# Turning the next batch's maxima ahead of the values of step 4 and the queries' projection, in a two-layer attention and mixture-of-experts kernel

## What was changed

The turn of the maxima of batch b+1 moves on TensorE from behind the projection of the queries of b+2 to the front of the values of step 4. Its instructions, their waits and the orders of all other engines are as before. In the last two batches nothing is projected at this place; in the last one nothing is turned.

```diff
@@ -2475,11 +2475,11 @@
                         query_turn(b + 2)
                     if n == 5 and not later(b):
                         floor_rows()
+                if within(b + 1):
+                    turn_maxima(b + 1)
                 values(b, par, 4)
                 if within(b + 2):
                     project_queries(b + 2, par)
-                if within(b + 1):
-                    turn_maxima(b + 1)
                 values(b, par, 5)
                 if not within(b + 1):
                     first_hidden()
```

## What the kernel has to compute

```python
q = _heads(query @ Wq.T + bq)
k = _heads(key @ Wk.T + bk)
v = _heads(value @ Wv.T + bv)
scores = jnp.einsum('bhqd,bhkd->bhqk', q, k) / np.sqrt(D_HEAD).astype(np.float32)
local = jnp.abs(idx[:, None] - idx[None, :]) <= WINDOW // 2
scores = jnp.where(local[None, None, :, :], scores, -jnp.inf)
attn = jax.nn.softmax(scores, axis=-1)
ctx = jnp.einsum('bhqk,bhkd->bhqd', attn, v)
return ctx @ Wo.T + bo
```

## The kernel as it stood

| | |
|---|---|
| median of 3 runs | 1030.86 us (1029.36 to 1034.56) |
| profiled execution, its own time | 1032.15 us |
| its span | 1030.4 us |
| mean granted TensorE clock | 0.847 of full speed |
| TensorE matmul busy | 785.1 us (76%) |
| VectorE busy | 723.0 us (70%) |
| GpSimd busy | 509.2 us (49%) |
| ScalarE busy | 488.0 us (47%) |
| chain that ended last | PE 52%, DVE 26%, issue 8%, POOL 6%, ACT 4% |

### One profiled run, no edit

One profiled execution on the slowest core, in us unless ns is written; L12 is line 12 of the kernel. 1 busy time (PEld: TensorE's weight loads), 2 busy tenths in 40 slices (PEclk: granted clock), 3 DMA queues, 4 the chain that ended last, 5 costly groups with the idle time before them and its releaser, 6 DMA issues.

```text
span 1030.4 us, 22111 instructions
## 1 busy us (share of the span) xinstructions
PE 785.1 (76%) x7596; PEld 567.6 (55%) x7597; DVE 723.0 (70%) x1567; ACT 488.0 (47%) x772; POOL 509.2 (49%) x485
## 2 busy tenths in 40 slices
PE   4277287799899999513878678686876799999995
PEld 3134165677777777301555445453544457678884
DVE  6985788755555555667788786787877566757774
ACT  4577754455555555422745354453554523224332
POOL 4767517566676663468565383644112332306631
PEclk9568559999999999755899586686878699999998
DMA  7164405475555559554222021111000001112210
GB/s 267 45 207 138 138 11 155 135 248 171 167 162 173 171 156 152 194 171 140 76 68 59 26 67 42 57 50 34 2 1 32 32 1 42 63 46 82 80 52 22
DMA packets 50871, 101.34 MB, mean 98 GB/s; under 512 B 8112, under 2 KB 30640, under 8 KB 50672
## 3 DMA queue, kind: packets, MB, share of 16 engines
q0 software_dynamic: 16416, 44.85, 16.3%
q1 hardware_dynamic: 34384, 55.52, 16.2%
HBM read 70.72 MB, written 29.62 MB: 97 GB/s over the span
## 4 chain that ended last, share of the span: by engine, by line
PE 52%; DVE 26%; issue 8%; POOL 6%; ACT 4%; DMA 2%; SPq 0%; DVEq 0%; ACTq 0%; POOLq 0%
PE ps L1966 13%; PE ps L1967 12%; PE ps L1968 12%; DVE X L1662 4%; PE ps L2092 3%; POOL HT L666 3%; PE ps L2117 3%; DVE ew_raw L1638 3%; DVE nm L1598 2%; PE ps L2260 2%; DVE shift L1677 1%; PE ps L2228 1%; DVE stats L1139 1%; PE ps L2250 1%; PE ps L2074 1%
## 5 line engine op out<-in xcount | busy, mean ns | idle before, releaser
L653 POOL DMA_INDIRECT HT<-h_rows,decs x160 | 157.1, 982 | 119.6 <-PE ps L2092 58.0
L666 POOL DMA_INDIRECT HT<-y_rows,slot_of x128 | 135.6, 1059 | 121.3 <-DVE X L1662 64.9
L1503 DVE SCALAR_TENSOR_TENSOR prod<-ps,act_s 128x256 f32<-128x256 f32 x80 | 33.9, 424 | 103.1 <-ACT act_s L939 102.9
L933 ACT ACTIVATE stage<-ps 128x1024 f16<-128x1024 f16 x80 | 81.7, 1022 | 43.5 <-PE ps L2092 41.7
L1966 PE MATMUL ps<-big,stage 128*128 x320 | 87.9, 275 | 0.2 <-issue 0.2
L1967 PE MATMUL ps<-big,stage 128*128 x320 | 87.7, 274 | 0.0
L1968 PE MATMUL ps<-big,stage 128*128 x320 | 87.7, 274 | 0.0
L1044 ACT ACTIVATE TM<-ps 128x768 f32<-128x768 f32 x64 | 51.6, 807 | 69.0 <-PE ps L2260 68.4
L1966 PE MATMUL ps<-big 128*128 128x256 f16 x240 | 69.6, 290 | 11.2 <-DVE big L1270 9.7
L1966 PE MATMUL ps<-big,H_hi 128*128 (+1 forms) x272 | 74.2, 273 | 4.0 <-DVE H_lo L1796 2.5
L1598 DVE TENSOR_REDUCE nm<-ps 128x4 f32<-128x768 f32 x64 | 60.9, 951 | 22.9 <-PE ps L2233 22.6
(11 more groups left out here) (413 smaller groups left out, 2487.1 us busy)
## 6 DMA issues: line engine op xcount, KB each, us to landing
y_rows<-HT SPq DMA_DIRECT2D x80, 256.0 KB
ew_raw<-in_wexp SPq DMA_DIRECT2D x14, 384.0 KB, 3.5
qa<-in_wexp SPq DMA_DIRECT2D x13, 384.0 KB, 3.4
TM<-in_wrest SPq DMA_DIRECT2D x9, 480.0 KB, 3.9
pc_raw<-in_wexp SPq DMA_DIRECT2D x7, 384.0 KB, 3.6
HT<-h_rows,decs POOLq DMA_INDIRECT x160
ew_raw<-in_wrest SPq DMA_DIRECT2D x5, 480.0 KB, 4.0
TM<-in_ctx SPq DMA_DIRECT2D x4, 512.0 KB, 8.6
```

The costliest lines, as they stand in the source:

```text
L653: nc.gpsimd.indirect_dma_start(out=G[:, s % BODY, 2 * D * j:2 * D * j + 2 * D], out_offset=None, in_=h_rows, in_offset=bass.IndirectOffset ...
L666: nc.gpsimd.indirect_dma_start(out=Z[:, (g // 2) * TOP_K + k, :], out_offset=None, in_=y_rows, in_offset=bass.IndirectOffsetOnAxis(ap=slot ...
L933: nc.scalar.activation(gT[:, q % 2, :], ps16[q % 2], ACT.Copy).then_inc(gt_done, 1)
```

## Expected

TensorE and VectorE stall each other at each batch's end; of about 1.4 us freed, projection, cast and L1583 leave 0.3 to 0.4. Five to six times 0.3 is 1.5 to 2 us of 1030.86: 1029.0 us, range 1025.0 to 1031.5.

## On the chip

New time over old: 0.9953, so close to no change.

The changed kernel took 1027.35 us (median of 20 runs, 1024.78 to 1035.19), the kernel before 1033.77 us beside it (20 runs, 1029.36 to 1039.06). The ratio is 0.9953, with a 95% interval of 0.9934 to 0.9972: about 4.9 us faster. The profiled execution took 1025.15 us.

What follows compares the result with a forecast made beforehand.

Steps and rivals of the forecast that it cites:

- the turn fits into the idle time ahead of the values of step 4: Ahead of values 4, TensorE idles 2.29 us until the reductions of L1623; the turn fits there and should delay nothing.
- VectorE works under the projection: At each batch's end, VectorE, idle 4.14 us before, copies nmT and makes low halves 6 and 7 during the projection.
- TensorE's waits of 0.99 and 0.30 us inside the values go: TensorE's waits for the low halves of steps 6 and 7 go; with the turn's 0.13 us, about 1.4 us earlier.
- the cast of the queries moves 0.13 us ahead: Behind the projection, ScalarE's cast, ending at 585.65, moves only 0.13 us ahead; L1583 then starts at about 585.55.
- The start of the first score rows that the prediction derives: Score rows 0 start when L1583 ends, near 586.8, and not at 587.34, their start in the chain.
- the time won comes back as a wait for the queries: TensorE gets to score rows 0 about 1.4 us earlier, but they need queries through the cast and L1583.
- 0.3 to 0.4 us a batch: Gain surviving at score rows 0 in batches 0 to 5, less on the first: 1.5 to 2 us in all.
- The strongest case named for a slower kernel: Some 12 keys' matmuls in 5 batches at 0.21, not 0.11 us: 6 us, 1035 us; slower by over 0.5%: chance 0.04.

Runs made afterwards that it cites:

- the kernel with the keys moved: Changed kernel with the first half of the keys' projection (12 matmuls) ahead of score rows 0, not behind: 1023.41 us, ratio 0.9894 to the kernel before.

## Review

### Why the prediction was right in direction and range, and too small in size

The prediction was 1029.0 us in a range of 1025.0 to 1031.5, with a gain of 1.5 to 2 us. Measured were 1027.35 us, and a gain of 0.47%, 4.9 us. Direction and range held; the size was missed by more than half. That 1029.0 us lies so near is in part luck: the base of the sum, the 1030.86 us of three runs, was 2.9 us under the 1033.77 us that twenty runs gave, and the gain was about 3 us too small.

**The main cause.** With the turn moved, VectorE works under the projection and no longer stalls there, and TensorE's matmuls in the attention ran more of the time at its full clock, while its idle time only moved. The stretch of five batches that the change acts on goes from VectorE's combination of the queries (L1583) at the end of batch 0 to that at the end of batch 5. Two profiles, of the kernel before and of its twin with a redundant wait on VectorE, show 218.3 and 218.6 us for it, and two of the changed kernel 211.8 and 210.4 us: 7.3 us less on average. TensorE's idle time in that stretch is 49.1 and 48.3 us in the first pair and 48.8 and 49.4 in the second; its busy time falls from 169.2 and 170.3 us to 163.0 and 161.0. Summed over the pieces between two changes of the granted clock, 79.0 and 82.1 us of the busy time before lie at half clock and 90.1 and 88.1 at full; after the change it is 69.8 and 65.8 us at half and 93.3 and 95.2 at full. Work that moves from half to full clock takes half the time, so the 12.8 us less at half account for about 6.4 us of the 7.7 us less of busy time. Behind the stretch, up to the last copy of the maxima, the changed kernel gives back 3.1 us (37.5 and 35.1 against 32.8 and 33.6 us, with a granted clock of 0.63 and 0.75 against 0.91 and 0.79), and gains 0.9 us in what is left (235.2 and 233.7 against 236.9 and 233.8 us). Ahead of the stretch the changed pair is 0.6 us longer, by the spread of batch 0 told below. That sums to 7.3 - 3.1 + 0.9 - 0.6, about 4.6 us, the difference of the four spans; the runs measured 4.9 and, in a second set, 4.8 (0.46% of 1033.64).

This is TensorE's book, and it has a limit. In VectorE's, the busy time is the same (172.8 and 173.0 us before, 173.2 and 173.5 after) and the idle time falls from 45.5 and 45.6 us to 38.6 and 36.9. In two other kernels in which VectorE has work under the projection (only its copy moved behind the low halves; the turn put between the values of step 4 and the projection), TensorE's matmuls took still less, 156.9 and 158.2 us, but its idle time grew to 54.7 and 53.3 us, and the stretch was 211.5 us in both. So a better clock alone did not bring the stretch under 210 us; what holds it there is not settled.

**How the clock comes into it.** Windows of the kernel before, end of batch 2 (granted clock is the third number from the end):

```profile
610.00:627.00 17.00, 11.45 (x88) 6.87 (x89) 10.71 (x17) 5.27 (x8) 9.11 (x7) 0.50 0.13 38
627.00:630.00 3.00, 1.71 (x52) 1.48 (x51) 2.75 (x6) 2.62 (x5) 0.00 (x0) 1.00 0.00 0
630.00:637.00 7.00, 7.00 (x49) 3.74 (x46) 5.41 (x12) 0.82 (x2) 0.94 (x1) 0.53 0.01 4
```

and after:

```profile
620.00:627.00 7.00, 5.05 (x87) 3.79 (x86) 4.24 (x9) 3.33 (x6) 0.00 (x0) 0.99 0.00 1
627.00:630.00 3.00, 3.00 (x19) 1.79 (x18) 2.89 (x7) 0.00 (x0) 0.00 (x0) 0.50 0.02 5
```

The same place in batch 3, the half clock behind the tail before, and the full clock in the profile after:

```profile
674.80:681.60 6.80, 6.60 (x42) 3.11 (x36) 4.71 (x11) 1.33 (x2) 1.10 (x2) 0.50 0.02 4
```

```profile
664.60:688.40 23.80, 20.02 (x284) 12.87 (x282) 20.20 (x42) 14.50 (x23) 12.10 (x11) 1.00 0.17 49
```

TensorE works at 1.2 GHz (0.50) or at 2.4 GHz (1.00). In batch 2 before, the full clock came 0.1 us ahead of the projection's end and lasted 3 us, in which TensorE was busy for 1.71 us and waited for VectorE's low halves for the rest; then 7 us of matmuls without a gap, the next batch's first scores and keys among them, ran at half. After, the full clock lasted 7 us, 5.05 of them busy, with 15 of the 24 matmuls of the queries' projection among them, and the half clock behind it lasted 3 us. Counted from the start of VectorE's last maxima of the batch (L1598), the full clock ended at the same place (11.4 us behind them before, 11.7 after); it began earlier, 4.9 and not 8.0 us behind them. The Trainium skill, in "TensorE: Matmul & The Clock Gate", section "What's actually happening", says that the clock has only two states and that the throttled one is the default, which activity releases; these rows agree in the two levels, 0.50 and 1.00. Over whole runs the mean granted clock is not higher (0.844 over 31 runs after, 0.845 over 51 before): it is what falls under the full clock that changed.

The tails of batches 1 to 4 in seven profiles, all but that of the kernel with the keys moved, show two things, 28 tails in all:

- Where the full clock begins 4.9 to 5.4 us behind the last maxima, the projection runs in part at full, and the next score rows start 10.6 to 10.9 us behind them, in nine tails; where it begins at 7.2 to 8.5 us they start at 11.9 to 13.6 us, in nineteen. One of the nine has VectorE stalled, so this part follows from where the clock stands, whatever the kernel. The changed kernel has four such tails in its two profiles, the kernel before and its twin none.
- Where the full clock begins late, it falls back to half for 6.8 us in all eleven tails with VectorE stalled (the kernel before, its twin, and the changed kernel with the stall put back), and in one of the eight with VectorE freed; in the other seven it holds for 23.9 us. Put back alone, the stall brought the 6.8 us back in three tails of three; taken away alone, with TensorE's order as before, it took them away in two of two, each from one profile. So the stall under the projection, and the waits of TensorE behind it, do cost clock; which of them it is, and why some tails get the full clock early, was not tried.

**Point by point.**

- That the turn fits into the idle time ahead of the values of step 4: right. It starts as soon as VectorE's second part of the maxima is there, and TensorE still waits 0.40 us for the reductions behind it.
- That VectorE works under the projection and that TensorE's waits of 0.99 and 0.30 us inside the values go: right, in every tail with a projection. The idle time of 4.1 us ahead of VectorE's copy of the turned maxima is 0.
- That the cast of the queries moves 0.13 us ahead: wrong. The cast starts at the end of the projection, and the turn stood behind that already; at the end of batch 1 it starts 7.81 us behind the last maxima before and 8.13 after, as the projection ran at half clock a little longer. The start of the first score rows that the prediction derives, 586.8 for 587.34, would also be 0.5 us earlier, not 0.3 to 0.4.
- That the time won comes back as a wait for the queries: right. A wait of 1.9 us ahead of the first score rows appears in each of these batches, and in the five-batch stretch 19.6 us of waits around the tails became 19.5 us. At the tail of batch 1 the gain is 0.0 us of the 0.3 to 0.4 forecast.
- **The term that was sized wrong** is "0.3 to 0.4 us a batch". It priced the projection and what follows at the clock that they had before. At the tail of batch 2 the same 24 matmuls of the projection took 3.65 and not 5.12 us, and 1.7 us were won from the last maxima to the first score rows. Over five batches it is 7.3 us, not 1.5 to 2. The 3.1 us given back at the low clock in the last stretch were missing from the sum as well.
- The strongest case named for a slower kernel was that longer idle time ahead of the score rows keeps TensorE at its lower clock, at a cost of up to 6 us. The clock was indeed the largest term, but on the other side in the five batches, and at 3.1 us against the change only in the last stretch.

**What each half of the change does.** The change moves the turn into TensorE's idle time and frees VectorE under the projection. With VectorE freed alone the kernel took 0.9960 of the time before (0.9937 to 0.9983), and its five-batch stretch 211.5 us. With the turn moved and VectorE stalled again for 4.2 us it took 0.9958 (0.9938 to 0.9979), and the stretch 214.8 us; the same wait in the kernel before, where it is redundant, took 1.0013 (1.0000 to 1.0027). So either half gives about 0.4%, and both together 0.47%: they don't seem to add up, but with these intervals the distance from a sum of 0.82% is at the edge of the noise.

**What stays open.** With the turn ahead of the projection but behind the values of step 4 the kernel took 0.9993 (0.9971 to 1.0016) although its profile shows a five-batch stretch of 211.5 us. Why it doesn't keep the gain in its median is not settled. Nor is why the last stretch falls to the low clock, though it goes with the freed VectorE: in the five profiles with VectorE freed it takes 34.5 to 38.6 us, in the three with it stalled 32.8 to 33.6 us. Batch 0 runs in 38.6 us at a clock of 0.96 in four of eight profiles and in 40.0 to 43.2 us at 0.84 to 0.91 in the other four. Of one kernel, the changed one, one profile shows the first and the other the second. The two groups differ already in the stretch ahead of batch 0, which no change here touches: 34.6 to 34.7 us at a clock of 0.61 in the first four, 35.8 to 36.2 at 0.58 in the others. Those 4 us are a part of the spread of 10 us between its runs, and single profiles must not be compared across that place.

### What to carry to other kernels

When an engine sits between two levels of clock, a removed wait is not priced by its length: work out which matmuls stand near the change of level, and give the price at both. A removed wait that comes back elsewhere can still pay, as in the five batches here, and the same edit can lose at the lower clock elsewhere, as in the 3.1 us behind them. Compare the same stretch between two anchors of the program in two profiles at least, with length, busy time and granted clock side by side, before a difference of half a per cent is put down to a line.

### What the runs showed of the hardware that was not expected

The granted clock in this attention runs in a repeating figure: 17 us at half while a batch's middle is worked, a piece of 3 us at full and 7 at half before the change (in the changed kernel often 7 at full and 3 at half, or 24 at full without a break), then about 17 us at full. A matmul of 256 columns steps by 0.21 us in one level and 0.11 in the other, also in the middle of one projection. Between two runs of one kernel the figure can start differently: the changed kernel's runs spread from 1024.78 to 1035.19 us. The Trainium skill, in "TensorE: Matmul & The Clock Gate", section "What's actually happening", says that the start of the faster state varies from run to run even for the same kernel; the two profiles of the changed kernel show such a variation in the middle of a kernel, with batch 0 at 38.56 us and a clock of 0.96 in one and 42.70 us and 0.84 in the other.
